# In the RWKV recurrence of the last stage: the mixture with one bounded exponential, as running sum plus new term

### What does this kernel compute?

```python
k = einsum('btc,hc->bth', x, Wk); r = v = einsum('btc,hc->bth', x, Wr)
def step(carry, kv_t):
    a, b, pp = carry
    kt, vt = kv_t
    ww = u + kt
    q = maximum(pp, ww)
    e1 = exp(pp - q)
    e2 = exp(ww - q)
    y = (e1 * a + e2 * vt) / (e1 * b + e2)
    ww2 = pp + w
    q2 = maximum(ww2, kt)
    e1b = exp(ww2 - q2)
    e2b = exp(kt - q2)
    return ((e1b * a + e2b * vt, e1b * b + e2b, q2), y)
out = einsum('bth,ch->btc', sigmoid(r) * y, Wo)
# the layer adds x and a dense product of xn to out
```

### What does the change do?

With `e_old` = exp(min(0, -(above + u))) and `e_new` = exp(min(0, above + u)), the kernel before computes `den = e_old * den_s + e_new` and `num = e_old * num_s + e_new * v`. Only the ratio of the two counts, so both are now divided by `e_old`: `den = den_s + e_new`, `num = num_s + e_new * v`, with `e_new` = exp(above + u), whose exponent is bounded at 30. `e_old`, its two clips and its exponential on ACT, and the two products with it on DVE are gone; the bound enters as the bias of the clip and of the exponential. `mix` has four operations in place of six: ACT's weights of the next block wait for the second of them (before: the fourth), the logarithm for the third (before: the fifth). DVE sets one more constant at the stage's start.

```diff
--- before.py
+++ after.py
@@ -61,6 +61,7 @@
 EXP_AND_LN = "natural_log_exp_and_others"
 EXP_MAX = 87.0
 DECAY_MAX = 88.0
+NEW_MAX = 30.0
 ROUND = 1.5 * 2.0**23
 ROUND_4096 = ROUND * 4096.0
 TURN = 6.283185
@@ -1983,7 +1984,8 @@
         mean_of = sb("dc_mean_of", [P, P])
         time_cols = sb("time_cols", [P, 2 * KT])
         first = time_cols[:, KT:2 * KT]
-        neg_first = sb("neg_first", [P, KT])
+        max_less_first = sb("max_less_first", [P, KT])
+        new_max = sb("new_max", [P, 1])
         decay = sb("decay", [P, KT])
         neg_decay = sb("neg_decay", [P, KT])
         eps = sb("dc_eps", [P, 1])
@@ -2003,7 +2005,6 @@
         above = sb("above", [P, KT, CHUNK])
         fade = sb("fade", [P, KT, CHUNK])
         enter = sb("enter", [P, KT, CHUNK])
-        e_old = sb("e_old", [P, KT, CHUNK])
         e_new = sb("e_new", [P, KT, CHUNK])
         enter_v = sb("enter_v", [P, KT, CHUNK])
         new_v = sb("new_v", [P, KT, CHUNK])
@@ -2037,14 +2038,13 @@
         sums_began = signal("sums_began", 1)
         top_ready = signal("top_ready", KT)
         above_ready = signal("above_ready", 1)
-        clipped = signal("clipped", 4 * KT)
+        clipped = signal("clipped", 3 * KT)
         enter_ready = signal("enter_ready", 1)
         fade_ready = signal("fade_ready", 1)
-        old_ready = signal("old_ready", 1)
         new_ready = signal("new_ready", 1)
         enter_v_ready = signal("enter_v_ready", 1)
         scanned = signal("scanned", 2 * KT)
-        mixed = signal("mixed", 6)
+        mixed = signal("mixed", 4)
         log_ready = signal("log_ready", 1)
         sunk = signal("sunk", 1)
         inverted = signal("inverted", 1)
@@ -2223,7 +2223,7 @@
                     .then_inc(above_ready.sem, 1)
 
             def running_sums(n):
-                earlier(dve, mixed, n, 2)
+                earlier(dve, mixed, n)
                 v.tensor_copy(states[:, 1:3, :, 0:1], states[:, 1:3, :, CHUNK:CHUNK + 1]).then_inc(sums_began.sem, 1)
                 now(dve, enter_ready, n)
                 now(dve, v_ready, n)
@@ -2241,23 +2241,18 @@
 
             def mix(n):
 
-                now(dve, old_ready, n)
+                now(dve, new_ready, n)
                 now(dve, scanned, n)
                 earlier(dve, log_ready, n)
                 earlier(dve, o_ready, n)
-                v.tensor_tensor(den[:, :, :], e_old[:, :, :], den_s[:, :, 0:CHUNK], ALU.mult).then_inc(mixed.sem, 1)
-                v.tensor_tensor(num[:, :, :], e_old[:, :, :], num_s[:, :, 0:CHUNK], ALU.mult).then_inc(mixed.sem, 1)
-                now(dve, new_ready, n)
-                now(dve, mixed, n, 1)
-                v.tensor_tensor(den[:, :, :], den[:, :, :], e_new[:, :, :], ALU.add).then_inc(mixed.sem, 1)
-                earlier(dve, mixed, n)
+                v.tensor_tensor(den[:, :, :], e_new[:, :, :], den_s[:, :, 0:CHUNK], ALU.add).then_inc(mixed.sem, 1)
                 v.tensor_tensor(new_v[:, :, :], e_new[:, :, :], v_[:, n % 2, :, :], ALU.mult).then_inc(mixed.sem, 1)
                 now(dve, gate_ready, n)
-                now(dve, mixed, n, 3)
+                now(dve, mixed, n, 1)
                 v.scalar_tensor_tensor(den[:, :, :], near_zero[:, n % 2, :, :], 1.0, den[:, :, :], ALU.add, ALU.mult)\
                     .then_inc(mixed.sem, 1)
-                now(dve, mixed, n, 4)
-                v.tensor_tensor(num[:, :, :], num[:, :, :], new_v[:, :, :], ALU.add).then_inc(mixed.sem, 1)
+                now(dve, mixed, n, 2)
+                v.tensor_tensor(num[:, :, :], num_s[:, :, 0:CHUNK], new_v[:, :, :], ALU.add).then_inc(mixed.sem, 1)
 
             def sink(n):
                 now(dve, log_ready, n)
@@ -2271,13 +2266,14 @@
                 v.tensor_tensor(o[:, :, :], num[:, :, :], den[:, :, :], ALU.mult).then_inc(o_ready.sem, 1)
 
             v.memset(eps[:, :], EPS).then_inc(decay_bounded, 1)
+            v.memset(new_max[:, :], NEW_MAX).then_inc(decay_bounded, 1)
             v.memset(top[:, :, CHUNK:CHUNK + 1], NO_DECAY_LEFT).then_inc(decay_ready, 1)
             v.memset(states[:, 1:3, :, CHUNK:CHUNK + 1], 0.0).then_inc(decay_ready, 1)
             join_branches(0)
             add_branches(0)
             dve.wait_ge(loaded, 16 * N_LOADS)
             v.tensor_scalar(time_cols[:, 0:KT], time_cols[:, 0:KT], DECAY_MAX, None, ALU.min).then_inc(decay_bounded, 1)
-            v.tensor_scalar(neg_first[:, :], first, -1.0, None, ALU.mult).then_inc(decay_bounded, 1)
+            v.tensor_scalar(max_less_first[:, :], first, -1.0, NEW_MAX, ALU.mult, ALU.add).then_inc(decay_bounded, 1)
             centre(0)
             for kt in range(KT):
                 v.tensor_tensor(dense[:, kt, :], dense[:, kt, :], disha[:, :], ALU.add).then_inc(dense_ready, 1)
@@ -2354,14 +2350,12 @@
                 f(fade[:, :, :], fade[:, :, :], ACT.Exp, scale=-1.0).then_inc(fade_ready.sem, 1)
 
             def weights_of_mix(n):
-                earlier(act, mixed, n, 4)
-                clip(n, e_old, 2, 1.0, first)
-                f(e_old[:, :, :], e_old[:, :, :], ACT.Exp, scale=-1.0).then_inc(old_ready.sem, 1)
-                clip(n, e_new, 3, -1.0, neg_first)
-                f(e_new[:, :, :], e_new[:, :, :], ACT.Exp, scale=-1.0).then_inc(new_ready.sem, 1)
+                earlier(act, mixed, n, 2)
+                clip(n, e_new, 2, -1.0, max_less_first)
+                f(e_new[:, :, :], e_new[:, :, :], ACT.Exp, scale=-1.0, bias=new_max[:, 0:1]).then_inc(new_ready.sem, 1)
 
             def log(n):
-                now(act, mixed, n, 5)
+                now(act, mixed, n, 3)
                 f(den[:, :, :], den[:, :, :], ACT.Ln).then_inc(log_ready.sem, 1)
 
             def invert(n):
@@ -2376,7 +2370,7 @@
                         .then_inc(rows_ready.sem, 1)
 
             nc.scalar.preload_act_table_set(EXP_AND_LN)
-            act.wait_ge(decay_bounded, 3)
+            act.wait_ge(decay_bounded, 4)
             f(neg_decay[:, :], time_cols[:, 0:KT], ACT.Exp).then_inc(decay_ready, 1)
             norm_scale(0)
             rsqrt(0)
```

### What does the profiler show before the change?

The page is one execution under the profiler, slowest core; times in us unless marked ns, Lnnn a source line. Parts: engine busy times, 40 slices in busy tenths (PEclk is TensorE's granted clock), DMA queues, the critical chain, the costliest instruction groups (busy, mean ns, idle before and its releaser), DMA issues. The chain is left out here.

```text
span 1997.6 us, 33175 instructions
## 1 busy us (share of the span) xinstructions
PE 1778.2 (89%) x10296; PEld 932.2 (47%) x10296; DVE 1264.2 (63%) x2781; ACT 1125.7 (56%) x2440; POOL 584.1 (29%) x799
## 2 busy tenths in 40 slices
PE   3569999869999999999999999999999999667886
PEld 3534444325545455454454554545545445224555
DVE  7544535255866857658567586585765856238987
ACT  4823334336655666556666665566655665337774
POOL 1427565502413224133142241322413314100000
PEclk9879999979999999999999999999999999878998
DMA  3641312140111211202212311021120210211100
GB/s 100 178 122 49 96 53 85 65 92 22 43 42 21 63 34 29 61 7 58 69 26 53 87 43 42 21 63 34 29 61 7 58 42 1 64 45 53 64 21 32
DMA packets 74621, 106.76 MB, mean 53 GB/s; under 512 B 8512, under 2 KB 50240, under 8 KB 74304
## 3 DMA queue, kind: packets, MB, share of 16 engines
q1 hardware_dynamic: 74560, 106.01, 20.6%
HBM read 57.53 MB, written 14.90 MB: 36 GB/s over the span
## 5 line engine op out<-in xcount | busy, mean ns | idle before, releaser
L1827 ACT ACTIVATE norm_work<-masked,neg_top 128x256 f32<-128x256 f32 x512 | 254.5, 498 | 151.9 <-DVE neg_top L1647 85.9
L1927 POOL TENSOR_SCALAR norm_work<-norm_work,inv_sums 128x256 f32<-128x256 f32 x512 | 248.1, 497 | 277.8 <-DVE inv_sums L1655 277.8
L1936 POOL TENSOR_TENSOR wide<-hidden,wide 128x512 bf16<-128x512 f32 x96 | 126.2, 1320 | 579.3 <-ACT wide L1865 579.3
L1647 DVE CUSTOM_DVE_ANT_0 masked<-banks,mask 128x256 f32<-128x256 f32 x496 | 187.8, 418 | 56.5 <-PE banks L1364 54.3
L94 PE MATMUL banks<-oT,layer_parts 128*128 128x512 bf16 (+1 forms) x512 | 195.5, 382 | 6.3 <-DVE oT L1707 4.6
L95 PE MATMUL banks<-oT,layer_parts 128*128 128x512 bf16 (+1 forms) x512 | 194.6, 380 | 0.0
L96 PE MATMUL banks<-oT,layer_parts 128*128 128x512 bf16 (+1 forms) x512 | 194.6, 380 | 0.0
L1381 PE MATMUL banks<-ident,norm_work 128*128 128x128 f32 x1024 | 155.6, 284 | 25.2 <-ACT wide L1834 14.7
L1364 PE MATMUL banks<-kT,q_hat 64*128 64x256 f32 x1024 | 147.6, 408 | 6.2 <-DVE kT L1599 6.2
L1381 PEld LDWEIGHTS banks<-ident,norm_work 128*128 128x128 f32 x1024 | 110.4, 142 | 82.1 <-POOL norm_work L1927 44.8
L1397 PE MATMUL banks<-wide,V 128*64 128x128 f32 x2048 | 143.8, 280 | 0.0
(11 more groups left out here) (321 smaller groups left out, 3667.5 us busy)
## 6 DMA issues: line engine op xcount, KB each, us to landing
halves_swapped<-raw SPq DMA_DIRECT2D x256, 128.0 KB, 2.3
rope<-in_rope SPq DMA_DIRECT2D x64, 256.0 KB, 4.9
whole_layer<-in_weights SPq DMA_DIRECT2D x16, 523.0 KB, 5.4
next_layer<-apart SPq DMA_DIRECT2D x16, 261.5 KB, 4.2
tk_x<-in_x SPq DMA_DIRECT2D x8, 512.0 KB, 3.7
hankel<-lags SPq DMA_DIRECT2D x8, 512.0 KB, 6.9
layer_parts<-lags SPq DMA_DIRECT2D x8, 512.0 KB, 7.3
gate_branch<-ACC SPq DMA_DIRECT2D x8, 512.0 KB, 3.2
```

The costliest lines, as they stand in the source:

```text
L1647: v.tensor_tensor_reduce(masked(u, e), ps[:, bank, at:at + 2 * WINDOW], mask_first[:, :] if first and w == 0 else mask[:, :], 1.0, -MASKED ...
L1827: f(probs[:, u % (DEEP + 1), e, :], masked(u, e), ACT.Exp, scale=-1.0, bias=neg_top[:, u % DEEP, e:e + 1], accum_out=sums[:, w, h:h + 1]). ...
L1927: g.tensor_scalar(probs[:, u % (DEEP + 1), e, :], probs[:, u % (DEEP + 1), e, :], inv_sums[:, w, 2 * p + e:2 * p + e + 1], 1.0, ALU.mult, ...
L1936: g.tensor_tensor(hh[0:rows, LO, j, :], hidden[0:rows, j % 2, :], hh[0:rows, HI, j, :], ALU.subtract)\
```

### How long did it take before?

| | |
|---|---|
| time, median of 3 | 2000.24 us (1999.12 to 2000.75) |
| the profiled execution: its own time, its span | 1999.35 us, 1997.6 us |
| PE busy over the span | 1778.2 us (89%) |
| DVE busy | 1264.2 us (63%) |
| ACT busy | 1125.7 us (56%) |
| 1880 to 1910 us (30 us of the last stage): PE, DVE, ACT busy | 25.77, 27.68, 19.67 us |
| 1940 to 1970 us: PE, DVE, ACT busy | 22.26, 22.43, 22.35 us |

### What did the forecast say?

No engine is saturated in the last stage; waits around a ring of DVE, TensorE and ACT bound it. 3.8 us (middle blocks) + 4.6 us (last two) = 8.4 us off 2000.24 us, giving 1991.8 us, between 1989.8 and 1995.0.

### Faster or slower?

The kernel needs nearly the same time, 0.34% less.

The changed kernel took 1993.50 us (median; 1991.34 to 1995.32) beside 1999.12 us before, a ratio of 0.9966 (95% interval 0.9956 to 0.9975), so it is about 5 to 9 us faster. A second set of runs gave 1992.6 beside 1999.05 us, 0.9968 (0.9955 to 0.9980). The forecast was 1991.8 us, 1989.8 to 1995.0, reckoned as 8.4 us off the 2000.24 us of the first three runs of the kernel before; the 1999.12 us are the median of seven.

The account below looks back on a forecast made before the run.

Parts of the forecast that it names:

- DVE's saving adds nothing to ACT's: Middle of the last stage: the 2.3 us of DVE work per block only become a longer wait for TensorE's mean.
- each of the last two blocks wins ACT's 2.32 us: Last-stage sinks at 1947 and 1970 us wait for ACT alone; each wins the 2.32 us of e_old, 4.6 us together.
- three middle blocks win their 1.26 us of wait for the logarithm: Last stage, three middle blocks: the sink's 1.26 us wait for the logarithm goes, 3.8 us together.
- a lower clock as the way to a slower kernel: Three middle blocks: shifted gaps halve TensorE's clock, adding 27 us, about 2018 us; chance of slower 0.02.
- the ring: Last stage: each block passes through DVE, TensorE and ACT in turn; products and mean take 8.9 us on it.

### Why was the prediction right, and where its sum was off?

The change takes two products of about 1.13 us per block off DVE, and two clips and an exponential, 2.3 us per block, off ACT. The kernel got 5.6 us faster (1993.5 beside 1999.1 us, ratio 0.9966, 0.9956 to 0.9975; in a second set 1992.6 beside 1999.05 us), where 8.4 us were forecast. The forecast time is nearer (1991.8 us, 1.7 us off) than the forecast gain (2.8 us off) because it was reckoned from a first median of 2000.24 us; that much of it is luck. The main cause is ACT's 2.3 us ahead of the logarithm of the denominator, which each of the last two blocks won in full: 4.6 of the 6.9 us that the trace shows from the middle blocks on. With DVE's two products alone put back the kernel took 1993.3 us, as the changed kernel does (1992.6 us beside it); with ACT's old weight alone put back it took 1998.2 us, against 1999.1 us before.

- **That DVE's saving adds nothing to ACT's: right.** DVE had the most busy time in the middle blocks, about 92% (27.68 of 30 us), and lost 19 us of it in all. The prediction said that in the middle blocks the time turns into a longer wait for TensorE's mean. The trace shows it: the wait grew from 0.93 or 0.94 us to 3.2 us in two blocks and 4.9 us in the third, and fell to 0.94 and 2.63 us when the two products were put back, with the same time for the whole kernel.
- **That each of the last two blocks wins ACT's 2.32 us: right.** The steps between the sinks (the operation that waits for the logarithm) fell by 2.37 and 2.22 us, 4.6 us as forecast, and rose by 4.6 us when ACT's old weight came back. Two small terms, which the sum did not have, nearly cancel. In the first of the two blocks ACT had also waited 0.14 us for DVE's fourth operation, which is gone. And the exponential now takes its bias from a tile and went from 1.06 to 1.15 us. The Trainium skill, ScalarE: Activation LUTs, section What ACT_TABLE_LOAD costs, puts a pointer operand at about 93 ns more than an immediate; the trace agrees with 0.09 us.
- **That three middle blocks win their 1.26 us of wait for the logarithm, 3.8 us together: right in kind, mis-sized.** Two blocks won 1.34 and 1.36 us, the third lost 0.35: 2.35 us in place of 3.8. In the third the wait for the logarithm went too, but the key products ahead of the mean took 5.40 us in place of 3.70: the granted clock averaged 0.69 in the first 2.6 us of them, between the half level (1.2 GHz) and the full one (2.4 GHz), after 2.44 us in which TensorE was idle. The prediction had named a lower clock as the way to a slower kernel, at 2% and all three blocks, and had put nothing of it into its sum. This is the term that failed, the clock of TensorE put at nothing: 1.70 us, which takes the forecast 8.4 us to 6.7; the trace has 6.9 us from the middle blocks on.
- **The slow block is part of the new rhythm, not chance.** In the changed kernel's two traces and in those with ACT's or DVE's part put back the key products of the same two of blocks 3 to 6 (counted from 0) have 5.40 us, though their last stage began at 1735.9 to 1738.1 us. In the kernel before only the first of the two has; its other slow stretch in these blocks fell on an output product (5.21 us in place of 3.72, at a granted clock of 0.50), where TensorE's idle time ahead of the next key products took it up. From 1832 to 1928 us both kernels have two slow stretches; the changed kernel has its second where the mean waits for it. With two products (overwritten later) put in the gap ahead of the key products of these four blocks, the key products took 3.70 us in every one of them and the four blocks 98.3 us in place of 101.7; that kernel took 1990.5 us beside 2000.3 us before. What remains open is why the clock falls behind the same gap of 2.44 us in one block and not in its neighbour. The Trainium skill, TensorE: Matmul & The Clock Gate, section What's actually happening, has the clock at two levels set by recent activity and calls the number of slow products variable from run to run. The trace agrees on the levels (stretches at 0.50 and at 1.00); the slow blocks did not vary here, they were the same two in all four traces.
- **The rest** of the distance, 6.9 us in these blocks against 5.6 us in the time (6.4 in the second set), fits the scatter of what comes ahead, but is not shown to be it: in the first pair of traces 1.08 us were lost ahead of these blocks, and the start of the stage scatters by 2.2 us over the changed kernel and its variants, with the kernel before within that scatter.

Either half of the change does in the middle blocks: with ACT's part put back the logarithm still came before the mean there. Only ACT's part works in the last two blocks. So DVE's half alone left 0.9 us, ratio 0.9997 (0.9988 to 1.0007), which is not distinguishable from nothing. In its trace the middle blocks did win their 2.3 us, but a slower output product at the end (6.43 us, against 5.27 before and 5.29 in the changed kernel) took back over 1 us.

### What carries over to other kernels?

Look for the wait that ends last at each stop of the ring, not for the busiest engine: 19 us off the engine with 92% busy time gave, taken alone, nothing that could be measured in the kernel's time, and 18.6 us off a less busy one, taken alone, gave the whole gain. A wait that goes away is worth only its own length, up to the next engine's arrival, and it should be counted block by block, since the tail of a pipeline has fewer partners than its middle. Where a ring runs through TensorE with gaps, put the risk of a slow clock into the sum: here it took a fifth of the forecast gain (1.70 of 8.4 us).

### What did the runs show of the hardware?

Two matrix products of 512 columns (1.98 us of TensorE time whose result is overwritten) in a gap of 2.44 us kept the granted clock at 1.00 and took 1.70 us off each of two blocks. Four of them, 3.70 us, kept the clock up as well, but began the key products of each of the four blocks 1.2 us later, which was more than that was worth: 102.7 us in place of 101.7 us for the stretch. Without filling, the clock fell behind a gap of 2.44 us in two of four blocks, and the eight recorded key products took 5.40 us in place of 3.70.
